# A macaron block (expert layer, linear attention, expert layer): the first dispatch's opening written out to tile 7, tiles 0 and 1 of the second normed on VectorE, picked rows added and loaded at later places

## The chip, the core and the metric

The kernel runs on one core of a Trainium2 chip. A core has five engines, each with its own instruction queue: TensorE (PE in the profile, its weight loads PEld), VectorE (DVE), ScalarE (ACT), GpSimd (POOL) and SyncE (SP, which here only starts DMAs). They wait for each other through semaphores. The metric is the device time of one execution in microseconds; lower is better.

## The reference

x has 32 x 256 tokens of 128 numbers. The same expert layer runs before and after a linear attention:

```python
x = x + 0.5 * ffn(layernorm(x)); x = x + attn(layernorm(x)); x = x + 0.5 * ffn(layernorm(x))

def ffn(x):            # 8 routed experts of inner width 256, 2 picked by each token, and a shared one
    shared = (silu(x @ shared_gate.T) * (x @ shared_up.T)) @ shared_down.T
    probs = sigmoid(x @ router_w.T + routing_bias)
    scores, indices = top_k(probs, 2); scores = scores / sum(scores)
    w[token, indices] += scores
    return shared + sum_e w[:, e] * ((silu(x @ gate_w[e]) * (x @ up_w[e])) @ down_w[e])

def attn(x):           # 16 heads of 8, phi(a) = silu(a) + 1, batches of 256 tokens
    q, k, v = x @ Wq.T + bq, x @ Wk.T, x @ Wv.T + bv
    kv = einsum("bhtd,bhte->bhde", phi(k * scale), v)
    return einsum("bhtd,bhde->bhte", phi(q * scale), kv) @ Wo.T + bo
```

## The kernel before

The 8192 tokens are 16 tiles of 512, and x stays in SBUF. The program has five stages.

**First dispatch** (f = 0). For each tile: the norm on DVE (`norm`: two `BN_STATS` a tile, then a chain of ten small steps a call, `normaliser`), the normed rows on ACT (`send_normalised`, L708, and a copy, `send_second`, L715), a transpose on PE (L943), its high part on ACT (`high`, L678) and low part on DVE (`low`, L1328), the router's logits on PE (L966), the choice of two experts and of a place for each row on DVE (`route`, 26 steps a batch, the first of them L1383; after step 14 it needs `ranks` from PE), and `row_tails` (L1446). Then POOL scatters the tile's rows to DRAM, eight indirect DMAs a tile (L633). Beside it runs the shared expert: `gate_up` on PE (L921 to L923), silu on ACT (L696), `multiply` on DVE (L1334), `down_shared` on PE (L1013), `add_shared` on DVE (L1339). Batches of the first dispatch are tile 0, tile 1, then pairs. The order on each engine is written by hand for batches 0 to 2 (`WRITTEN_OUT = 3`), and after that comes from a loop over batches. In the loop `split_high` and `split_low` (L663, L1344) also split one expert's weights for each of tiles 4 to 8, after three that are written out; `norm` is called in the loop for tiles 8 to 11 at once and for 12 to 15 at once. A tile's send buffer is one of six, so tile t waits for the scatters of tile t - 6. `first_table` and `mixed_constants` stand in batch 4 (tiles 6, 7).

**First slots.** 68 slots of 256 rows: SP loads the rows (`load_rows`, L507, six buffers, so slot n waits for the results of slot n - 6), PE does gate, up and down products, and DVE writes the results (`slot_results`, L1790). POOL scatters them to DRAM, two indirect DMAs a slot (L645). There are 12 result buffers. The picked results of a tile come back by `load_picks` on SP (L527, two buffers, y_pair) and are added to x by two `add_pick` on DVE (L1683), the second with the next norm's statistics. `pick_places` gives the slot at which SP issues the load and the slot at which DVE adds. SP must wait there until all scatters up to that tile's last slot have landed, and its queue runs in order. For f = 0 the load and the first add stand at the same slot number: tile 0 at 40 (last slot 30, `LEAVE` 10), tile 1 at 43, and so on; ten tiles (`LATE = 10`) are added in this stage.

**Middle.** Turns 0 to 17 do the attention of one tile and the second dispatch of another. The six late tiles are added in turns 0, 1, 3, 4, 5, 6. For the second dispatch's norm DVE computes the variance, POOL takes the power (`deviation`, L622), and DVE makes the shift (`shift_rows`, L1317).

**Second slots**, like the first, and a **tail** with the last picks and the stores.

POOL clears five buffers at the start (L610 to L614). PE warms up with 18 products of the identity.

## Time and profile before

| | us |
|---|---|
| median of 3 runs (774.94 to 776.71) | 775.2 |
| the profiled execution | 777.83 |
| its span, first to last instruction | 776.1 |
| dispatch, first slots, middle, second slots, tail (ends at) | 184, 367, 577, 755, 776 |
| PE, DVE, POOL busy | 688.4, 550.5, 539.5 |

A row of the timeline gives the start, the duration, the engine, the line and the tiles; what stands in brackets is how long the engine had waited and for whom. The small DVE steps are dependent on each other and run every 0.2 to 0.26 us though each is busy for 0.16 to 0.23: a DVE at 80% in them is full.

### The profile page before, as it was taken

To read this page: it belongs to the slowest core of one execution; us is meant where nothing else is said; L and a number is where in the kernel's file an instruction comes from. 1 tells how busy PE (TensorE), PEld (TensorE's weight loads), DVE (VectorE), ACT (ScalarE), POOL (GpSimd) and SP (SyncE) were. 2 spreads that over 40 slices of the span, in tenths; PEclk is the share of its full clock that TensorE was granted. 3 is DMA by queue.
4 is the path that set the end of the run, shared out by engine and by line. 5 is a ranking of instruction groups with operands and counts; after the bars stand their busy time and mean duration, and the time that the engine had idled before them with its cause. 6 is when DMAs were issued, how large, how long until landed. Compare 5 with 4: busy or idle time off the path is not lost.

```text
span 776.1 us, 17587 instructions
## 1 busy us (share of the span) xinstructions
PE 688.4 (89%) x4981; PEld 612.8 (79%) x4981; DVE 550.5 (71%) x1842; ACT 469.2 (60%) x865; POOL 539.5 (70%) x569
## 2 busy tenths in 40 slices
PE   5586967969999969999899999999989999999980
PEld 4475766859999969998667777777669999999980
DVE  6686877886555538886679987787787555577772
ACT  3335534525766747686777676766547767777750
POOL 3474777777777777777447676767777777777772
PEclk8588867999999989999999999999999999999995
DMA  9313221143354346554203111111333453567765
GB/s 280 97 52 121 76 65 52 53 121 109 103 161 136 100 118 188 173 179 120 79 27 100 43 42 46 43 42 46 88 101 103 130 163 105 159 188 222 222 195 169
DMA packets 63445, 89.65 MB, mean 116 GB/s; under 512 B 13174, under 2 KB 43768, under 8 KB 63352
## 3 DMA queue, kind: packets, MB, share of 16 engines
q1 hardware_dynamic: 46456, 53.63, 24.6%
q0 software_dynamic: 16896, 34.90, 13.3%
q8 instruction: 44, 0.72, 0.4%
q14 instruction: 49, 0.40, 0.2%
HBM read 46.36 MB, written 42.12 MB: 114 GB/s over the span
## 4 chain that ended last, share of the span: by engine, by line
PE 61%; DVE 13%; DMA 4%; issue 4%; POOL 3%; ACT 1%; SPq 1%; POOLq 0%; DVEq 0%; ACTq 0%
PE y_bank L1119 13%; PE g_bank L921 4%; PE y_bank L1013 4%; PE u_bank L923 4%; PE u_bank L922 4%; PE u_bank L921 4%; PE g_bank L923 4%; PE g_bank L922 4%; PE g_bank L992 3%; PE u_bank L993 2%; POOL x_rows L633 2%; PE route_bank L1073 2%; PE y_bank L1196 2%; DMA send<-x_rows 2%; PE tr_bank L943 2%
## 5 line engine op out<-in xcount | busy, mean ns | idle before, releaser
L633 POOL DMA_INDIRECT x_rows<-send,send_to x256 | 248.9, 972 | 129.5 <-issue 72.5
L645 POOL DMA_INDIRECT y_rows<-send,y_to x272 | 266.5, 980 | 84.6 <-issue 68.4
L1778 DVE TENSOR_TENSOR h<-silu_g,u_bank 128x512 f32<-128x512 f32 x136 | 93.4, 687 | 115.3 <-ACT silu_g L822 109.7
L797 ACT ACTIVATE slot_gu<-w_gu 128x1024 fp32r x130 | 137.7, 1059 | 38.8 <-issue 35.6
L1119 PE MATMUL y_bank<-w_dn,h 128*128 x1088 | 144.4, 276 | 0.8 <-DVE x L1339 0.4
L1119 PEld LDWEIGHTS y_bank<-w_dn,h 128*128 128x128 f32 x1088 | 133.7, 192 | 1.2 <-issue 1.2
L921 PE MATMUL g_bank<-xT_hi,slot_gu 128*128 128x256 f32 x260 | 85.2, 328 | 9.4 <-DVE xT_lo L1769 8.3
L1013 PEld LDWEIGHTS y_bank<-w_dn,h 128*128 128x128 f32 x512 | 65.5, 203 | 26.7 <-issue 26.0
L822 ACT ACTIVATE silu_g<-g_bank 128x512 f32<-128x512 f32 x136 | 79.0, 581 | 8.8 <-PE g_bank L923 8.5
L1013 PE MATMUL y_bank<-w_dn,h 128*128 128x128 f32 x512 | 67.1, 287 | 16.3 <-DVE x L1339 16.3
L696 ACT ACTIVATE silu_g<-g_bank 128x512 f32<-128x512 f32 x64 | 38.0, 597 | 67.8 <-PE u_bank L923 42.4
L922 PE MATMUL u_bank<-xT_lo,slot_gu 128*128 128x256 f32 x260 | 73.3, 282 | 0.0
L921 PE MATMUL u_bank<-xT_hi,slot_gu 128*128 128x256 f32 x260 | 73.3, 282 | 0.0
L923 PE MATMUL u_bank<-xT_hi,slot_gu 128*128 128x256 f32 x260 | 73.3, 282 | 0.0
L922 PE MATMUL g_bank<-xT_lo,slot_gu 128*128 128x256 f32 x260 | 73.1, 281 | 0.0
L923 PE MATMUL g_bank<-xT_hi,slot_gu 128*128 128x256 f32 x260 | 73.1, 281 | 0.0
L921 PEld LDWEIGHTS g_bank<-xT_hi,slot_gu 128*128 128x128 f32 x260 | 49.5, 190 | 13.9 <-DVE xT_lo L1769 12.4
L708 ACT ACTIVATE send<-x,shift,rstd 128x128 f32<-128x128 f32 x128 | 52.5, 482 | 10.3 <-DVE shift L1301 8.0
L1790 DVE TENSOR_TENSOR send<-y_bank,send 128x256 f32<-128x256 f32 x136 | 57.0, 419 | 1.0 <-PE y_bank L1119 0.5
L1683 DVE TENSOR_TENSOR x<-y_pair,x 128x512 f32<-128x512 f32 x64 | 43.9, 686 | 12.6 <-DMA y_pair<-y_rows 12.5
L922 PEld LDWEIGHTS g_bank<-xT_lo,slot_gu 128*128 128x128 f32 x260 | 49.9, 192 | 0.0
L922 PEld LDWEIGHTS u_bank<-xT_lo,slot_gu 128*128 128x128 f32 x260 | 49.5, 190 | 0.0
(258 smaller groups left out, 1478.1 us busy)
## 6 DMA issues: line engine op xcount, KB each, us to landing
send<-x_rows SPq DMA_DIRECT2D x130, 130.0 KB
y_pair<-y_rows SPq DMA_DIRECT2D x32, 512.0 KB
y_rows<-send,y_to POOLq DMA_INDIRECT x272
x<-x_in SPq DMA_DIRECT2D x16, 256.0 KB, 7.3
x_rows<-send,send_to POOLq DMA_INDIRECT x256
out<-x SPq DMA_DIRECT2D x16, 256.0 KB
w_raw<-w_experts SPq DMA_DIRECT2D x15, 256.0 KB, 3.5
x_rows<-pad SPq DMA_DIRECT2D x16, 130.0 KB, 2.3
```

Of the source, the lines that this page charges most:

```text
L633: pool.indirect_dma_start(x_rows, bass.IndirectOffsetOnAxis(ap=send_to[b % SEND_TO_RING][:, w, k:k + 1], axis=0), send[ring_of(f, t)][:, w ...
L645: pool.indirect_dma_start(y_rows, bass.IndirectOffsetOnAxis(ap=y_to[k][:, j:j + 1], axis=0), result_rows(f, s)[:, j, :], None).then_inc(y_ ...
L708: last = act.activation(send[ring_of(f, t)][:, 0, j, 0:P], x_sub(t, j), ACT.Identity, bias=bias, scale=scale)
L797: act.activation(slot_gu[n % 2][:].rearrange("p a n -> p (a n)"), w_gu[:, bass.ds(e, 1)].rearrange("p e a n -> p (e a n)").bitcast(F32), A ...
L822: act.activation(silu_g[n % 2][:], g_bank[n % 2][:], ACT.Silu).then_inc(slot_silu_done, 1)
L921: pe.matmul(bank_ap, w_parts[0], x_parts[0], start=True, stop=False)
L922: pe.matmul(bank_ap, w_parts[0], x_parts[1], start=False, stop=False)
L923: return pe.matmul(bank_ap, w_parts[1], x_parts[0], start=False, stop=True)
L1013: last = pe.matmul(shared_bank[:, s], h[t % 2][c][:, s], w_dn[:, 0, c, :], start=(c == 0), stop=(c == HALVES - 1))
L1119: last = pe.matmul(y_bank[par][:, j * P:(j + 1) * P], h[par][0][:, c * ROWS + j * P:c * ROWS + (j + 1) * P], w_dn[:, bass.ds(e[j % len(e)] ...
L1778: dve.tensor_tensor(h[par][0][:], silu_g[par][:], u_bank[par][:], ALU.mult).then_inc(slot_h_done, 1)
L1790: dve.tensor_tensor(result_rows(f, s), y_bank[n % 2][:, 0:ROWS].rearrange("p (j d) -> p j d", j=JS), row[:, :, WEIGHT:WEIGHT + 1].to_broad ...
```

## The change

The opening is written out to tile 7 (`WRITTEN_OUT = 4`), and in another order: batches 2 and 3 are routed in one piece with `ranks` right after `route`'s half, the silu of tiles 0 to 5 stands further back on ACT. Three splits of weights are in the opening or just behind it instead of six; the others follow two to a batch (`SPLIT_IN`). The norm of tiles 8 to 11 becomes two of two tiles: 8, 9 in the opening, 10, 11 in batch 4. The five clears move from POOL to DVE, four at the start and `pad` into tile 1's routing. Warm-up goes to 15 products. In the slots of f = 0, tile t is added at slot 42 + 3t and loaded at place 45 + 3t; eight tiles instead of ten are added there, and the other eight in turns 0 to 7 of the middle. For f = 1 the places are as before, and the last stores stand earlier in SP's queue. Tiles 0 and 1 of the second dispatch get the whole chain of ten DVE steps instead of DVE, POOL, DVE.

```diff
-LEAVE = (10, 8)
-BETWEEN = 5
-LATE = 10
+LEAVE = (15, 8)
+ADD_LEAVE, BETWEEN = (12, 8), (3, 2)
+LATE = 8
-LATE_TURN = {10: 0, 11: 1, 12: 3, 13: 4, 14: 5, 15: 6}
+LATE_TURN = {t: t - LATE for t in range(LATE, TILES)}
-    calls = [... ((0,), (1,), (2, 3), (4, 5), (6, 7), (8, 9, 10, 11), (12, 13, 14, 15))]
+    calls = [... ((0,), (1,), (2, 3), (4, 5), (6, 7), (8, 9), (10, 11), (12, 13, 14, 15))]
-WARM_UP = 18
-WRITTEN_OUT = 3
+WARM_UP = 15
+WRITTEN_OUT = 4
+SPLIT_IN = {4: (3, 4), 5: (5, 6), 6: (7, 8)}
...
-                loads.append(max(last_slot(f, t) + LEAVE[f], adds[t - Y_RING] + BETWEEN if t >= Y_RING else 0))
-                adds.append(max(loads[t], adds[t - 1] + 2 if t else 0))
+                adds.append(max(last_slot(f, t) + ADD_LEAVE[f], adds[t - 1] + BETWEEN[f] if t else 0,
+                                adds[t - Y_RING] + ROW_RING - 1 if t >= Y_RING else 0))
+                loads.append(adds[t] + LEAVE[f] - ADD_LEAVE[f])
...
             for f in range(2):
-                if f == 1:
-                    for t in range(LAG_G):
-                        deviation(t)
                 for t in range(tiles):
                     ffn_tile(f, t)
...
                 router(f, 3)
+                ranks(f, 2)
                 gate_up_tile(f, 1)
-                ranks(f, 2)
                 down_shared(f, 0)
+                transpose_x((FFN, f, 4))
+                router(f, 4)
+                transpose_x((FFN, f, 5))
+                router(f, 5)
                 gate_up_tile(f, 2)
                 down_shared(f, 1)
...
                 route(f, 1, 0, MASK_STEP)
+                dve.memset(pad[:], 0.0).then_inc(cleared, 1)
                 low((FFN, f, 2))
...
-                multiply_tile(f, 0)
                 route(f, 2, 0, ROUTE_STEPS)
                 row_tails(f, 2)
+                multiply_tile(f, 0)
+                norm(3)
                 multiply_tile(f, 1)
...
                     if attn:
                         add_attention(i)
                         norm_stats((FFN, 1, i))
-                        variance(i)
+                        if i < LAG_G:
+                            normaliser(NORM_OF[(FFN, 1, i)][0], 0, NORM_STEPS)
+                        else:
+                            variance(i)
```

VectorE's order in batch 4 of the first dispatch, behind `mixed_constants` (L1473 before), up to tile 7's products. Before:

```order
277 L1328 TENSOR_TENSOR xT_lo1<-tr_bank,xT_hi1 128x512
278 L1339 SCALAR_TENSOR_TENSOR x<-y_bank0,x 128x512
279 L1334 TENSOR_TENSOR h1_0<-silu_g0,u_bank0 128x512
280 L1334 TENSOR_TENSOR h1_1<-silu_g1,u_bank1 128x512
281 L1339 SCALAR_TENSOR_TENSOR x<-y_bank0,x 128x512
```

After:

```order
279 L1341 TENSOR_TENSOR xT_lo1<-tr_bank,xT_hi1 128x512
280 L1274 BN_STATS stats0<-x 128x6 x4
281 L1295 TENSOR_SCALAR half_var<-stats0 128x8
...
290 L1314 SCALAR_TENSOR_TENSOR shift0<-stats0,rstd0 128x8
291 L1352 SCALAR_TENSOR_TENSOR x<-y_bank0,x 128x512
292 L1347 TENSOR_TENSOR h1_0<-silu_g0,u_bank0 128x512
293 L1347 TENSOR_TENSOR h1_1<-silu_g1,u_bank1 128x512
```

The norm of tiles 10 and 11, eleven rows, now stands ahead of the addition of tile 5's shared result (L1339 before, L1352 now).

ScalarE's order in the opening, from the silu of tile 2 on. Before:

```order
25 L696 ACTIVATE silu_g0<-g_bank0 128x512
26 L696 ACTIVATE silu_g1<-g_bank1 128x512
27 L708 ACTIVATE send4<-x,shift1,rstd1 128x128 x4
28 L678 ACTIVATE xT_hi0<-tr_bank 128x512
29 L708 ACTIVATE send5<-x,shift1,rstd1 128x128 x4
30 L696 ACTIVATE silu_g0<-g_bank0 128x512
31 L696 ACTIVATE silu_g1<-g_bank1 128x512
32 L708 ACTIVATE send0<-x,shift0,rstd0 128x128 x4
```

After:

```order
31 L695 ACTIVATE silu_g0<-g_bank0 128x512
32 L695 ACTIVATE silu_g1<-g_bank1 128x512
33 L719 ACTIVATE score_silu<-score_safe 128x16
34 L707 ACTIVATE send0<-x,shift0,rstd0 128x128 x4
35 L695 ACTIVATE silu_g0<-g_bank0 128x512
36 L695 ACTIVATE silu_g1<-g_bank1 128x512
37 L677 ACTIVATE xT_hi2<-tr_bank 128x512
```

Tiles 4 and 5 are sent ahead of tile 2's silu, and tile 6's normed rows (send0) stand between the silu of tile 2 and that of tile 3.

## Rows read from the trace of the kernel before

**Rows 1.** Busy time by stage: width, PE, PEld, DVE, ACT, POOL, PEclk, DMA share, GB/s.

```profile
0.00:184.00 184.00, 136.85 (x809) 120.47 (x810) 139.74 (x515) 77.41 (x162) 119.44 (x140) 0.81 0.33 103
184.00:367.00 183.00, 174.14 (x1466) 170.70 (x1465) 116.41 (x324) 125.88 (x202) 139.71 (x143) 0.98 0.49 141
367.00:577.00 210.00, 201.05 (x1191) 147.26 (x1190) 170.74 (x674) 140.59 (x305) 139.71 (x144) 1.00 0.18 57
```

**Rows 2.** Timeline of POOL in the first dispatch: start, us, engine, instruction, [wait].

```profile
37.42 0.96 POOL L633 DMA_INDIRECT x_rows<-send,send_to  x1 [3.75 <-DVE number_weight L1435]
77.48 0.96 POOL L633 DMA_INDIRECT x_rows<-send,send_to  x1 [8.92 <-DVE number_weight L1435]
119.48 0.96 POOL L633 DMA_INDIRECT x_rows<-send,send_to  x1 [0.87 <-issue]
```

**Rows 3.** Timelines of DVE and POOL at the start; landing of tiles 1 to 3.

```profile
4.53 3.95 DVE L1282 TENSOR_SCALAR half_var<-stats 128x4 f32<-128x4 f32 x1
6.10 1.83 POOL L611 MEMSET pad<- 128x2080 f32 x1
10.82 0.76 DVE L1261 BATCH_NORM_STATS2 stats<-x 128x6 f32<-128x256 f32 x2
33.29 0.69 DVE L1328 TENSOR_TENSOR xT_lo<-tr_bank,xT_hi 128x512 fp32r<-128x512 f32 x1 [3.11 <-ACT xT_hi L678]
DMA to landing us min/median/max: 4.2/4.5/4.8
```

**Rows 4.** Timeline of DVE: route of batches 3, 4, 5, 8; a norm; shared additions.

```profile
48.93 1.44 DVE L1261 BATCH_NORM_STATS2 stats<-x 128x6 f32<-128x256 f32 x4
52.45 0.68 DVE L1339 SCALAR_TENSOR_TENSOR x<-y_bank,x 128x512 f32<-128x512 f32 x1
69.58 0.22 DVE L1383 TENSOR_TENSOR z_part<-route_bank,bias_b 128x64 f32<-128x64 f32 x1
88.00 0.22 DVE L1383 TENSOR_TENSOR z_part<-route_bank,bias_b 128x64 f32<-128x64 f32 x1
102.96 0.68 DVE L1339 SCALAR_TENSOR_TENSOR x<-y_bank,x 128x512 f32<-128x512 f32 x1
107.57 0.69 DVE L1339 SCALAR_TENSOR_TENSOR x<-y_bank,x 128x512 f32<-128x512 f32 x1 [2.74 <-PE y_bank L1013]
109.38 0.22 DVE L1383 TENSOR_TENSOR z_part<-route_bank,bias_b 128x64 f32<-128x64 f32 x1
157.18 0.20 DVE L1383 TENSOR_TENSOR z_part<-route_bank,bias_b 128x64 f32<-128x64 f32 x1
```

**Rows 5.** Timeline of PE: the down product of tile 6.

```profile
103.78 3.75 PE L1013 MATMUL y_bank<-w_dn,h 128*128 128x128 f32 x16 [7.19 <-DVE x L1339]
```

**Rows 6.** Timeline of DVE in the first slots: results of slots 0, 38, 39, 67; SP's first pick load.

```profile
183.75 0.42 DVE L1790 TENSOR_TENSOR send<-y_bank,send 128x256 f32<-128x256 f32 x1
280.04 0.42 DVE L1790 TENSOR_TENSOR send<-y_bank,send 128x256 f32<-128x256 f32 x1
281.25 0.39 SPq L527 DMA_DIRECT2D y_pair<-y_rows  x1
290.68 0.43 DVE L1790 TENSOR_TENSOR send<-y_bank,send 128x256 f32<-128x256 f32 x1 [0.28 <-PE y_bank L1119]
366.99 0.42 DVE L1790 TENSOR_TENSOR send<-y_bank,send 128x256 f32<-128x256 f32 x1
```

**Rows 7.** Second slots, DVE and SP: results of slot 32, pick load at place 38.

```profile
666.22 0.42 DVE L1790 TENSOR_TENSOR send<-y_bank,send 128x256 f32<-128x256 f32 x1
667.59 0.39 SPq L527 DMA_DIRECT2D y_pair<-y_rows  x1
```

**Rows 8.** Chain of the tail (a pick's flight) and SP's last pick loads.

```profile
759.59 4.33 DMA y_pair<-y_rows
765.61 0.46 SPq L531 DMA_DIRECT2D out<-x  x1
766.50 0.36 SPq L527 DMA_DIRECT2D y_pair<-y_rows  x1
```

**Rows 9.** Timeline of DVE in turn 0 of the middle.

```profile
377.51 0.16 DVE L1317 SCALAR_TENSOR_TENSOR shift<-stats,rstd 128x4 f32<-128x4 f32 x1 [1.17 <-POOL rstd L622]
```

More of the change, by code:

```diff
@@ L74 @@
 POWER_AFTER = 4
-STEPS_OF = [POWER_STEPS if items[0][:2] == (FFN, 1) else NORM_STEPS for items in NORMS]
+STEPS_OF = [POWER_STEPS if items[0][:2] == (FFN, 1) and items[0][2] >= LAG_G else NORM_STEPS for items in NORMS]
 STEPS_BEFORE = [sum(STEPS_OF[:q]) for q in range(len(NORMS) + 1)]
@@ L553, in _ @@
                 loads = [t for t in range(tiles) if load_place(f, t) < slots]
-                stores = [t for t in range(tiles) if first_add(f, t) + LEAVE[f] - 3 < slots] if f else []
+                stores = [t for t in range(tiles) if first_add(f, t) + ROW_RING - 1 < slots] if f else []
                 if f == 0:
@@ L567, in _ @@
                     for t in stores:
-                        if first_add(f, t) + LEAVE[f] - 3 == s:
+                        if first_add(f, t) + ROW_RING - 1 == s:
                             store_tile(t)
-                for t in range(len(loads), tiles):
-                    load_picks(f, t)
-                    if f and t - Y_RING >= len(stores):
-                        store_tile(t - Y_RING)
-            for t in range(tiles - Y_RING, tiles):
+                if f == 0:
+                    for t in range(len(loads), tiles):
+                        load_picks(f, t)
+            stored_tiles = len(stores)
+            for t in range(len(loads), tiles):
+                load_picks(1, t)
+                while t < tiles - Y_RING and stored_tiles < t:
+                    store_tile(stored_tiles)
+                    stored_tiles += 1
+            for t in range(stored_tiles, tiles):
                 store_tile(t)
@@ L746, in dispatch @@
                 high((FFN, f, 3))
+                silu_tile(f, 0)
                 send_second(f, 2)
                 send_second(f, 3)
+                route_silu(f, 2)
                 silu_tile(f, 1)
-                route_silu(f, 2)
-                split_high(1)
-                silu_tile(f, 2)
                 send_normalised(f, 4)
@@ L778, in dispatch @@
                             silu(f * tiles + ts[1], c)
+                    for e in SPLIT_IN.get(b, ()):
+                        split_high(e)
                     for t in ts:
-                        if 1 <= t < EXPERTS:
-                            split_high(t)
                         if t == tiles - 3:
@@ L1705, in dispatch @@
                 low((FFN, f, 3))
-                multiply_tile(f, 0)
                 route(f, 2, 0, ROUTE_STEPS)
                 row_tails(f, 2)
+                multiply_tile(f, 0)
+                norm(3)
                 multiply_tile(f, 1)
-                norm(3)
                 add_shared(f, 0)
+                low((FFN, f, 4))
+                low((FFN, f, 5))
+                route(f, 3, 0, ROUTE_STEPS)
+                row_tails(f, 3)
                 multiply_tile(f, 2)
+                add_shared(f, 1)
                 norm(4)
-                add_shared(f, 1)
-                low((FFN, f, 4))
                 multiply_tile(f, 3)
-                low((FFN, f, 5))
+                add_shared(f, 2)
+                low((FFN, f, 6))
+                multiply_tile(f, 4)
+                low((FFN, f, 7))
+                add_shared(f, 3)
+                norm(5)
+                multiply_tile(f, 5)
+                add_shared(f, 4)
                 padding_constants()
-                add_shared(f, 2)
-                for t in range(1, 4):
-                    split_low(t)
+                for e in range(1, 3):
+                    split_low(e)
                 for b in range(WRITTEN_OUT, len(BATCHES[f])):
@@ L1750, in dispatch @@
                         table_piece(f, "dispatched")
+                    for e in SPLIT_IN.get(b, ()):
+                        split_low(e)
                     for t in ts:
-                        if 1 <= t < EXPERTS:
-                            split_low(t)
                         if t == tiles - 3:
@@ L1860, in _ @@
             last_set.then_inc(cleared, 1)
+            dve.memset(nobody_pad, 0.0)
+            dve.memset(passed[:], 0.0)
+            dve.memset(single[:], 0.0)
+            dve.memset(cell_value[:], 0.0).then_inc(cleared, 1)
             def constants():
```

55 lines of the change are left out of this document (29 added, 26 removed).

## The prediction, made before the changed kernel was run

> **What bounds the kernel now.** I read the busy time by stage first [rows 1]. In the first dispatch PE works for 136.85 of 184 us at a mean granted clock of 0.81, DVE for 139.74, POOL for 119.44, so no engine is full over the whole. In the slots PE works for 174.14 of 183 and paces them; in the middle PE again, 201.05 of 210. So a step off PE's path in the slots or the middle is worth little, and one in the dispatch what the wait that ends last there gives. Second, the timelines of POOL and DVE in the dispatch. POOL waits 3.75 us ahead of tile 1, 8.92 us ahead of batch 3 (tile 4) and 0.87 ahead of batch 5 [rows 2]; each wait is for DVE's routing. DVE routes batch 3 from 69.58, batch 4 from 88.00, batch 5 from 109.38 and the last, 8, from 157.18 [rows 4], and slot 0's results are at 183.75 [rows 6] at the end of DVE's row of work behind that last routing, while POOL is still scattering. So from batch 4 on DVE's list sets the stage's end, with PE's answers in it: the addition at 107.57 waited 2.74 us for a down product that took 3.75 us and had itself waited 7.19 for DVE's addition at 102.96 [rows 4, 5]. Third, the slots. Results come every 2.53 us (slot 38 at 280.04 less slot 0 at 183.75, by 38), but slot 39 comes 10.64 us behind slot 38 [rows 6]: the pick load stands at place 40 of SP's queue, waits for all scatters to slot 30, goes at 281.25, and the row loads behind it are late. The cost is 10.64 - 2.53 = **8.1 us**. From slot 39 to 67 it is 76.31 us, 28 slots of 2.53 are 70.8, so the picks of ten tiles cost 5.5 more.
>
> **The start and the opening.** POOL's clears keep DVE's `half_var` for 3.95 us (POOL's `pad`, 1.83 us, lies in it) [rows 3]. The Trainium skill ("SBUF — State Buffer", "Who interferes with whom") says that DVE and GpSimd take one port pair in turns, and that row agrees. On DVE the clears can't meet POOL's. But the norm of tile 1, now at 10.82, needs tiles that land 4.2 to 4.8 us after their issue at 3.73, so at 8.0 to 8.5: I take **2.5 us** off for tile 0's routing. `pad` on DVE I cost by POOL's row, 1.83; it goes into the 3.11 us that DVE waits ahead of 33.29 [rows 3], so nothing. The skill ("VectorE: DVE Perf Modes", "Zero memsets can be issued as uint32 (trn2)") counts one cycle for each f32 element; that would be 2.2 us as an estimate, and hidden too.
>
> POOL's waits ahead of tile 1 and tile 4 [rows 2] then mostly go: tile 1 starts at about 34, batch 2 at 44, batch 3 at 65 for 77.48. That gain of 12 us lasts only if batch 4 is routed as much earlier. I laid DVE's new order out by hand with the durations of before. Ahead of route(4) DVE must still make the products of tiles 2 to 5 (1.3 each), the additions 1 to 4 (0.68 [rows 4]), norms 4 to 7, the low parts of 6 and 7 and two splits, and it waits some 2.2 us for the silu of tile 3 (ScalarE has tile 6's normed rows ahead of it, the second order fence) and some 2.2 for the high part of a split. Route(4) starts at 87 to 90, before at 88.00 [rows 4]. So POOL gets a new wait of **12 to 15 us** ahead of tile 6, which eats its gain, and the dispatch stands at this point where it stood.
>
> **Behind route(4).** The norm of tiles 10 and 11 is now ahead of the addition of tile 5, for which PE's down product of tile 6 waits (the first order fence). A norm of two tiles is 52.45 - 48.93 = 3.5 us [rows 4]. Before, the norms of 8 to 11 were in one call behind this; one more chain of ten steps (about 2.0 us of the 3.5) is added, and all 3.5 are moved onto this chain. Three splits move into batches 5 and 6, about 1.5 us of DVE. Sum 5.0, for DVE's end. PE meanwhile idles longer, so stays at the lower of its two levels (1.2 GHz) where a down product takes 3.75 us [rows 5], against about 2.0 at 2.4 GHz; one more product at that speed gives 1.5. I take **+6.5 for slot 0** (183.75 to about 190.3). Bounds: -1, if all goes into DVE's waits for PE such as the 2.74, plus what the start gave; +9 with the late route(4) and slow products.
>
> **The first slots.** At place 45 SP arrives with slot 39's results, about 290, and the scatters to slot 30 have landed at about 281.2 (where SP was let go before [rows 6]) plus 5 for POOL's later x scatters: 286.5. It has 3.8 us in hand, so the stall of **8.1 goes**. POOL doesn't bound the slots: two scatters take 2.54 us a slot, the same as PE, but it stays some 9 us ahead of where a result buffer is needed.
>
> Against that, the load is now issued one slot ahead of the addition. For f = 1 the load at place 38 goes 0.95 us behind slot 32's results (666.22 + 0.42, 667.59) [rows 7], and a pick takes 4.33 us in the tail [rows 8]. By the same rule the rows of tile 0 land 0.43 + 0.95 + 4.33 = 5.7 us behind slot 39, and DVE wants them about 2.53 + 2.25 = 4.8 behind it, so it waits 0.9 us for each of eight tiles. In the slots row loads and scatters share the queues: between 4.33 and 5.6 (0.9 to 2.2 of wait) I take 1.2. The work of an addition itself lies beside PE in this stage (DVE is busy for 116.41 of 183 us [rows 1]), so I take the wait as the cost: 8 x 1.2 = 9.6, less the 5.5 of before, **+4.1**. Bounds: no wait and 0.55 an addition as before, 4.4 - 5.5 = -1.1; wait and addition both in full, 8 x 2.75 - 5.5 = +16.5. The skill ("DMA: Bandwidth & Descriptors", "Anatomy of one DMA — SWDGE (gpsimd) path") fits a transfer at 2.0 us plus bytes over 436 GB/s, an estimate of 3.2 us for 512 KB: no wait at all, a sum some 5 us lower. The row of 4.33 in a quiet tail speaks against it.
>
> **Middle and tail.** Turns 2 and 7 get an addition of two tiles' parts that they did not have, and none goes from the others, but PE is full there and DVE has 170.74 of 210 [rows 1]. Turns 0 and 1 have ten DVE steps of 0.2 where DVE waited 1.17 us for POOL's power [rows 9]: 2.0 for 1.5. I count **+1.5** for the stage, from -1 to +4. In the tail the load of the last pick goes without the store ahead of it (765.61 and 766.50 [rows 8]): **-0.7**.
>
> **Sum.** +6.5 - 8.1 + 4.1 + 1.5 - 0.7 = +3.3. Span 776.1 to 779.4. The profiled execution took 777.83, 1.7 more than its span and 2.6 more than the median of 775.2; the sum is a difference and so carries over: 775.2 + 3.3 = **778.5**.
>
> **Rivals.** A change of 0.3% (2.3 us) is about what a measurement of this kernel can tell from no change.
>
> *B, faster.* DVE's moved work is taken up in its waits for PE: route(4) comes early with batch 3, the norm of 10 and 11 fills the 2.74 us wait and PE's 7.19 [rows 4, 5] shrinks by what the opening won. Slot 0 at 183 to 184: 0 - 8.1 + 4.1 + 1.5 - 0.7 = -3.2, 772; with picks at their lower bound, 767. For it speaks that the wait of 8.92 [rows 2] shows the chain of DVE and PE was loose there; against it, the rows of small steps are close to full. Chance 0.25.
>
> *C, the picks cost more, slower.* Place: DVE in slots 40 to 64, where the wait for y_pair holds back that slot's results and so PE's next bank. It decides from a flight above about 5.6 us: at 6.9 the wait is 3.5 a tile, eight tiles +28, of which PE's and DVE's slack takes half: +14 against the 9.6 counted in the forecast and the additions in part besides (+5): 788. For it speaks that a slot has 2 scatters and a row load on the same queues (DMA share 0.49 [rows 1]), against it the 4.33. Chance 0.12.
>
> *D, SP's stall stays, slower.* POOL's new wait ahead of tile 6 grows past the 15 us and is not given back, so y scatters start over 4 us later against slot 0 than before; then SP stands at place 45 by the surplus, at most the old 8.1: 778.5 + 3 to 8, about 784. Chance 0.08.
>
> *E, nothing moves:* slot 0 only 3 to 4 us later, as part of the norm hides, all else as in the sum: 775.3. Chance 0.2.
>
> The forecast itself, 776.5 to 782, has 0.35. Range: 770 to 787 leaves out most of C and little of B. Faster by over 0.3% (under 772.9): most of B, **0.24**. Within: E and the lower edge of the forecast, **0.28**. Slower: the rest, **0.48**.
>
> **What would show it.** In the profile of the changed kernel: `half_var` at 0.2 us and the norm of tile 1 at 8.0 to 8.5; a POOL wait of 12 to 15 us ahead of the scatter of tile 6; route of batch 4 at 87 to 90, of batch 8 at 163, slot 0 at 190. If slot 0 is at 184, the middle term was wrong and B holds. Slot 39 should be 2.5 behind slot 38, with eight DVE waits of 0.9 to 2.2 us for y_pair; waits of 3 and more are C, a gap at SP's pick load is D. Slot 67 at 368 (before 366.99 [rows 6]). The stage of the middle should keep its 210 us within 4.

## The result

The changed kernel takes 784.91 us in the median (781.22 to 786.21) against 775.21 (774.94 to 776.71): slower, a ratio of 1.0093 with a 95% interval of [1.0062, 1.0125]. A second measurement beside other executions of the kernel before gave 783.91 against 776.64, 1.009 [1.0058, 1.0122]. So the medians are 9.7 and 7.3 us apart: under 1% both times, and both intervals lie clear of 1. The profiled execution has a span of 783.5 us, 7.4 more than before.

The two traces, stage by stage. "Before" is rows 4, 6 and 7; the times are the starts of rows of DVE.

| | before | after | change |
|---|---|---|---|
| route of batch 4 | 88.00 | 93.21 | +5.2 |
| results of slot 0 | 183.75 | 192.38 | +8.63 |
| slot 38 to slot 39 | 10.64 | 2.54 | -8.10 |
| slot 39 to slot 67 | 76.31 | 81.19 | +4.88 |
| slot 67 to the first of the second slots | 216.67 | 219.32 | +2.65 |
| second slots | 171.41 | 171.95 | +0.54 |
| from there to the end | 21.0 | 19.8 | -1.2 |
| span | 776.1 | 783.5 | +7.4 |

Rows of the changed kernel's timelines that answer to the rows of before. First the start (to [rows 3]): start, us, engine, line, tiles, and in brackets the wait.

```profile
3.55 0.77 DVE L1274 BATCH_NORM_STATS2 stats<-x 128x6 f32<-128x256 f32 x2
...
4.35 0.28 DVE L1295 TENSOR_SCALAR half_var<-stats 128x4 f32<-128x4 f32 x1
...
8.69 0.77 DVE L1274 BATCH_NORM_STATS2 stats<-x 128x6 f32<-128x256 f32 x2 [1.63 <-DMA x<-x_in]
...
28.11 1.79 DVE L1715 MEMSET pad<- 128x2080 f32 x1 [0.38 <-issue]
```

`half_var` takes 0.28 us for 3.95, the norm of tile 1 is at 8.69 for 10.82, and `pad` costs DVE 1.79.

POOL in the dispatch (to [rows 2]):

```profile
33.89 0.97 POOL L635 DMA_INDIRECT x_rows<-send,send_to  x1 [2.64 <-DVE number_weight L1448]
...
68.18 0.97 POOL L635 DMA_INDIRECT x_rows<-send,send_to  x1 [4.01 <-DVE number_weight L1448]
...
102.29 0.96 POOL L635 DMA_INDIRECT x_rows<-send,send_to  x1 [14.04 <-DVE number_weight L1448]
...
127.47 0.97 POOL L635 DMA_INDIRECT x_rows<-send,send_to  x1 [4.97 <-DVE number_weight L1448]
```

The waits ahead of tiles 1 and 4 shrank from 3.75 and 8.92 to 2.64 and 4.01, and a new one of 14.04 us stands ahead of tile 6, with 4.97 ahead of tile 8 for 0.87.

DVE and PE from the end of the opening to slot 0 (to [rows 4 to 6]):

```profile
57.98 0.23 DVE L1396 TENSOR_TENSOR z_part<-route_bank,bias_b 128x64 f32<-128x64 f32 x1 [1.97 <-PE route_bank L971]
...
65.28 0.23 DVE L1429 TENSOR_TENSOR place<-y_bank,filled 128x64 f32<-128x64 f32 x1 [2.80 <-PE y_bank L983]
...
74.84 1.28 DVE L1347 TENSOR_TENSOR h<-silu_g,u_bank 128x512 f32<-128x512 f32 x2 [2.19 <-ACT silu_g L695]
...
80.87 0.69 DVE L1347 TENSOR_TENSOR h<-silu_g,u_bank 128x512 f32<-128x512 f32 x1 [1.80 <-ACT silu_g L695]
...
83.94 1.44 DVE L1274 BATCH_NORM_STATS2 stats<-x 128x6 f32<-128x256 f32 x4
...
92.60 0.69 DVE L1357 TENSOR_TENSOR w_gu<-w_raw,w_gu 128x512 fp32r<-128x512 f32 x1 [2.21 <-ACT w_gu L662]
...
93.21 0.22 DVE L1396 TENSOR_TENSOR z_part<-route_bank,bias_b 128x64 f32<-128x64 f32 x1
...
107.95 1.41 DVE L1274 BATCH_NORM_STATS2 stats<-x 128x6 f32<-128x256 f32 x4
...
111.33 0.68 DVE L1352 SCALAR_TENSOR_TENSOR x<-y_bank,x 128x512 f32<-128x512 f32 x1
...
115.94 0.69 DVE L1352 SCALAR_TENSOR_TENSOR x<-y_bank,x 128x512 f32<-128x512 f32 x1 [2.75 <-PE y_bank L1017]
...
117.75 0.22 DVE L1396 TENSOR_TENSOR z_part<-route_bank,bias_b 128x64 f32<-128x64 f32 x1
...
166.31 0.20 DVE L1396 TENSOR_TENSOR z_part<-route_bank,bias_b 128x64 f32<-128x64 f32 x1
...
192.38 0.42 DVE L1810 TENSOR_TENSOR send<-y_bank,send 128x256 f32<-128x256 f32 x1
```

```profile
43.31 0.80 PE L925 MATMUL g_bank<-xT_hi,w_gu 128*128 128x512 f32 x1 [3.48 <-DVE h L1347]
...
112.16 1.83 PE L1017 MATMUL y_bank<-w_dn,h 128*128 128x128 f32 x7 [7.40 <-DVE x L1352]
```

DVE waits again and again in the opening: for the ranks (2.80), for silus (2.19, 1.80), for the high part of a split (2.21). PE waits 3.48 us for the products of tile 0, and later 7.40 us for the addition of tile 5.

Part of this is the one execution and not the order. The stretch from 76 to 80 us in this profile and in a second one of the same kernel (`after_again`, below): width, PE, PEld, DVE, ACT, POOL busy, then PE's granted clock as a share of full speed, DMA share, GB/s.

```profile
76.00:80.00 4.00, 4.00 (x12) 3.17 (x11) 2.01 (x4) 1.91 (x5) 3.08 (x4) 0.57 0.19 61
76.00:80.00 4.00, 4.00 (x31) 3.73 (x30) 2.09 (x4) 2.49 (x6) 3.08 (x4) 1.00 0.16 50
```

At the lower clock PE's products for tile 4 are late, and DVE waits 1.06 and 1.80 us for their silus; in the second profile it waits 0.59 and 0.71. From the routing of batch 0 to that of batch 4 it is 79.1 us here and 77.4 there, 71.8 before.

The first slots (to [rows 6, 7]), DVE and SP's queue, one pick of eight shown whole, and two more waits:

```profile
288.70 0.42 DVE L1810 TENSOR_TENSOR send<-y_bank,send 128x256 f32<-128x256 f32 x1
...
291.24 0.42 DVE L1810 TENSOR_TENSOR send<-y_bank,send 128x256 f32<-128x256 f32 x1
...
292.60 0.39 SPq L529 DMA_DIRECT2D y_pair<-y_rows  x1
...
296.98 0.69 DVE L1696 TENSOR_TENSOR x<-y_pair,x 128x512 f32<-128x512 f32 x1 [0.67 <-DMA y_pair<-y_rows]
...
305.92 0.69 DVE L1696 TENSOR_TENSOR x<-y_pair,x 128x512 f32<-128x512 f32 x1 [1.74 <-DMA y_pair<-y_rows]
...
324.50 0.73 DVE L1696 TENSOR_TENSOR x<-y_pair,x 128x512 f32<-128x512 f32 x1 [2.26 <-DMA y_pair<-y_rows]
...
372.43 0.42 DVE L1810 TENSOR_TENSOR send<-y_bank,send 128x256 f32<-128x256 f32 x1
```

No gap behind slot 38, and DVE waits for `y_pair` at each of the eight first additions: 0.67, 1.74, 1.90, 2.26, 0.81, 1.74, 1.69 and 1.70 us, 12.5 in all. From the issue of such a load to its addition it is 3.8 to 4.7 us.

### The profile page after: what moved, and what is told of

The parts are those of the page before. It is cut to its first block, busy times and chain, and to the rows that moved or that the text cites. A ratio compares the mean times of both kernels' runs of the same rounds, so it can differ in the third digit from the quotient of the medians.

```text
span 783.5 us, 17597 instructions
## 1 busy us (share of the span) xinstructions
PE 689.1 (88%) x4975; PEld 612.8 (78%) x4975; DVE 553.8 (71%) x1873; ACT 469.9 (60%) x865; POOL 532.9 (68%) x562
## 4 chain that ended last, share of the span: by engine, by line
PE 64%; DVE 19%; DMA 5%; issue 5%; ACT 3%; POOL 2%; SPq 1%; POOLq 0%; DVEq 0%; ACTq 0%
PE y_bank L1132 13%; PE y_bank L1017 5%; PE g_bank L925 5%; PE u_bank L926 4%; PE u_bank L927 4%; PE u_bank L925 4%; PE g_bank L927 4%; PE g_bank L926 4%; DMA y_pair<-y_rows 3%; PE g_bank L996 3%; PE u_bank L997 3%; PE tr_bank L947 2%; PE y_bank L1209 2%; PE route_bank L1086 2%; DVE stats L1274 2%
## 5 line engine op out<-in xcount | busy, mean ns | idle before, releaser
L1798 DVE TENSOR_TENSOR h<-silu_g,u_bank 128x512 f32<-128x512 f32 x136 | 93.3, 686 | 111.1 <-ACT silu_g L826 107.7
L826 ACT ACTIVATE silu_g<-g_bank 128x512 f32<-128x512 f32 x136 | 79.1, 582 | 9.7 <-PE g_bank L927 9.0
```

The lines of the kernel that those rows point to most:

```text
L826: act.activation(silu_g[n % 2][:], g_bank[n % 2][:], ACT.Silu).then_inc(slot_silu_done, 1)
L1798: dve.tensor_tensor(h[par][0][:], silu_g[par][:], u_bank[par][:], ALU.mult).then_inc(slot_h_done, 1)
```

## The parts, each alone

Four kernels came first: three that each have one part of the change, and the changed kernel with its additions moved.

**The places of the picked rows alone** (`picks_only`), on the kernel before:

```diff
-LEAVE = (10, 8)
-BETWEEN = 5
-LATE = 10
+LEAVE = (15, 8)
+ADD_LEAVE, BETWEEN = (12, 8), (3, 2)
+LATE = 8
-LATE_TURN = {10: 0, 11: 1, 12: 3, 13: 4, 14: 5, 15: 6}
+LATE_TURN = {t: t - LATE for t in range(LATE, TILES)}
```

(and the three lines of `pick_places`).

> The kernel before with the new places of the picked rows alone (adds at slot 42 + 3t, loads at place 45 + 3t, eight tiles in the slots, eight in turns 0 to 7); dispatch, clears and norms as before. Theory (the effects of the parts add up): slot 0 at 183.8, no gap behind slot 38 (2.5 us for 10.64), slot 39 at 282.5, then 81 us to slot 67 (76.3 before) with eight DVE waits for y_pair of 0.7 to 2.3: slot 67 at 363.7, 3.2 earlier than before. Of the 2.65 that the middle grew in the changed kernel one half or all is here: median 773 to 775.5. Rival (SP's stall was only moved): POOL is as early as before but SP reaches place 45 8 us earlier than in the changed kernel, 1.4 us after the scatters of slot 30 landed by my sum; if the landing is later, a gap of 1 to 4 us stays behind slot 38 or 39 and the median is 775 or more.

Measured: 778.89 us (776.56 to 783.13) against 775.74, ratio 1.0049 [1.0026, 1.0072]. The slots did as expected: slot 0 at 181.26, 2.49 us from slot 38 to 39, 80.46 to slot 67 at 360.92, 6.1 us earlier than before. Of these 6.1 only 3.6 are the slots' (179.66 us from slot 0 to 67 for 183.24); slot 0 was 2.5 us earlier already, which the edit doesn't touch. But the middle took 224.33 us for 216.67, far over both expectations. The rows of the seam, DVE first and then PE:

```profile
373.77 0.16 DVE L1318 SCALAR_TENSOR_TENSOR shift<-stats,rstd 128x4 f32<-128x4 f32 x1 [3.50 <-POOL rstd L623]
...
374.33 1.22 PE L1184 MATMUL y_bank<-attn_raw,kv_sb 128*128 128x128 f32 x4 [3.35 <-DVE kv_sb L1851]
```

and PE's granted clock there (width, PE, PEld, DVE, ACT, POOL busy, then the clock, as a share of full speed, DMA share, GB/s):

```profile
365.00:370.00 5.00, 5.00 (x33) 3.89 (x33) 4.09 (x9) 3.02 (x6) 3.78 (x5) 1.00 0.31 87
370.00:375.00 5.00, 1.65 (x8) 1.20 (x8) 0.74 (x4) 2.83 (x8) 3.10 (x4) 0.81 0.31 111
375.00:380.00 5.00, 4.31 (x13) 2.78 (x13) 1.54 (x4) 3.13 (x8) 0.00 (x0) 0.50 0.01 3
380.00:385.00 5.00, 5.00 (x19) 3.97 (x19) 4.17 (x15) 0.20 (x1) 1.02 (x1) 0.50 0.36 107
385.00:390.00 5.00, 5.00 (x27) 3.84 (x26) 2.15 (x12) 4.76 (x11) 0.00 (x0) 0.83 0.00 0
```

DVE waits 3.50 us for POOL's power. POOL ends the scatters of the results at 372.65, 11.7 us behind slot 67 (before 9.2), because the slots were shortened and POOL was not. PE waits 3.35 for DVE, and then its clock stands at 0.50, the lower of its two levels (1.2 GHz), for some ten microseconds. Turn 0 takes 9.49 us for 7.16 and turn 2 15.11 for 10.80. So this part alone turns its gain of 3.6 us in the slots into a loss. The rival on SP's margin is out: no gap is left.

**The opening alone** (`opening_only`): the changed kernel with `pick_places`, `LATE`, `LATE_TURN` and the norms of tiles 0 and 1 put back as they were.

```diff
-LEAVE = (15, 8)
-ADD_LEAVE, BETWEEN = (12, 8), (3, 2)
-LATE = 8
+LEAVE = (10, 8)
+BETWEEN = 5
+LATE = 10
...
-                        if i < LAG_G:
-                            normaliser(NORM_OF[(FFN, 1, i)][0], 0, NORM_STEPS)
-                        else:
-                            variance(i)
+                        variance(i)
```

> The changed kernel with the places of the picked rows, LATE and the norms of tiles 0 and 1 of the second as before: the opening, the clears and the splits alone. Theory: slot 0 at 192.4 (8.6 later), POOL's first y scatter at 209.5 (201.3 before), so the gap behind slot 38 stays at 7 to 8 us: median 775.2 + 8 = 783. Rival (PE ahead of POOL gives the loss back in the stall): the gap shrinks to 3 or less since the slots are later against the scatters, median 779.

Measured: 781.99 us, 1.0084 [1.0057, 1.0112]. Slot 0 at 189.46, the gap behind slot 38 still 9.71 us, POOL's first result scatter at 206.12. The loss in the dispatch goes through to the end; the rival, that PE being late against POOL would take it back in SP's stall, falls: POOL is later too, by 4.8 us where slot 0 is later by 5.7, and the gap shrinks by that 0.9 alone.

**The norms of tiles 0 and 1 alone** (`norms01_only`), on the kernel before:

```diff
-                if f == 1:
-                    for t in range(LAG_G):
-                        deviation(t)
...
-                        variance(i)
+                        if i < LAG_G:
+                            normaliser(NORM_OF[(FFN, 1, i)][0], 0, NORM_STEPS)
+                        else:
+                            variance(i)
```

> The kernel before with one edit: tiles 0 and 1 of the second dispatch's norm take all ten steps on DVE, POOL's two powers are gone. Theory (it is nearly free): turns 0 and 1 together 0 to 1 us longer, median 775.2 to 776.2. Rival (this is the 2.65 us that the middle grew in the changed kernel): median 777.9.

Measured: 780.03 us (776.0 to 784.47), 1.0058 [1.0034, 1.0082]: dearer than either expected. The profile is of an execution of 776.15 us, one of the two fastest of the ten, so it can't show what the median paid for. In it the middle takes 219.46 us for the 216.67 of before and the 216.55 of `opening_only`. Turn 0 is at 7.61 for 7.16, as worked out, turn 1 at 14.93 for 13.27 and turn 3 at 14.06 for 13.21. PE waits 3.04 us for DVE's mask in turn 1 (1.24 before), and its granted clock is 0.83 between 385 and 395:

```profile
386.86 0.19 PE L974 MATMUL route_bank<-mask,before 128*128 128x40 bf16 x1 [3.04 <-DVE mask L1400]
```

```profile
380.00:385.00 5.00, 3.82 (x24) 2.88 (x24) 4.49 (x20) 3.31 (x7) 0.00 (x0) 1.00 0.33 105
385.00:390.00 5.00, 2.80 (x10) 0.95 (x10) 4.31 (x25) 3.12 (x9) 0.00 (x0) 0.83 0.00 0
390.00:395.00 5.00, 5.00 (x30) 4.37 (x31) 3.38 (x13) 2.22 (x5) 1.94 (x2) 0.83 0.04 13
```

The changed kernel has the same wait of 3.04 us, and its clock stayed at 1.00 in the profile shown. So what this part costs differs from execution to execution with the clock; that is read from two profiles, and why the clock fell in one and not in the other stays open, and with it the cause of the 780.03.

**Additions one slot later** (`adds_at_43`), on the changed kernel:

```diff
-ADD_LEAVE, BETWEEN = (12, 8), (3, 2)
+ADD_LEAVE, BETWEEN = (13, 8), (3, 2)
```

With `LEAVE` at 15 the load of tile t stays at place 45 + 3t.

> The changed kernel with each of the eight additions one slot later (43 + 3t), the loads where they are (45 + 3t). Theory (DVE's waits for y_pair are the flight less one slot): the eight waits of 0.7 to 2.3 us, 12.5 in all, become nothing, slots 39 to 67 take 72 to 76 us for 81.2, the time is 5 to 9 us below the changed kernel, 776 to 780. Rival (the time of the picks is DMA contention or DVE's work, and the waits only show it): 79 us or more for the 28 slots, time within 2 us of the changed kernel.

Measured: 778.32 us, 1.0024 [1.0006, 1.0042] against before, 5 to 7 us less than the changed kernel. No DVE wait for `y_pair` is left and slot 39 to 67 takes 73.61 us for 81.19. The term of the picks is thereby shown: it was DVE waiting for a flight that had only one slot. So 12.5 us of waiting had cost 7.6. Of these, 3 are lost again in the middle (222.28), where PE's clock is 0.50 from 380 to 385. POOL now ends 19.5 us behind slot 67, but that isn't what it hangs on: `norm_behind_add` (below) has the same middle with POOL ending 12.3 behind.

## The opening and the norm, taken apart

**The norm behind the addition** (`norm_behind_add`), on the changed kernel:

```diff
-                    if b + 2 < len(BATCHES[f]) and NORM_OF[(FFN, f, BATCHES[f][b + 2][0])][1] == 0:
-                        norm(NORM_OF[(FFN, f, BATCHES[f][b + 2][0])][0])
                     if b > 0:
                         add_shared(f, ts[0] - 1)
+                    if b + 2 < len(BATCHES[f]) and NORM_OF[(FFN, f, BATCHES[f][b + 2][0])][1] == 0:
+                        norm(NORM_OF[(FFN, f, BATCHES[f][b + 2][0])][0])
```

> The changed kernel with one swap in DVE's loop over batches: the norm of a later pair or four stands behind the addition of the tile before (tile 5 in batch 4) instead of ahead of it. Theory (the norm of tiles 10 and 11 holds PE's down product of tile 6, which then runs late at the low clock): route of batch 5 comes 2 to 3.5 us sooner behind that of batch 4 (24.5 in the changed kernel, 21.4 before), slot 0 2 to 4 us sooner, median 2 to 4 us below the changed kernel. Rival (DVE's list is full there, and it is its length that counts, not its order): the step from route to route stays at 24 to 24.5 and slot 0 within 1 us.

Measured: 779.01 us, 1.0052 [1.003, 1.0074], 5 to 6 us below the changed kernel by the medians and 3 by the ratios to the kernel before. Rows of DVE and PE (to 107.95 to 117.75 and PE's 112.16 above):

```profile
90.46 0.22 DVE L1396 TENSOR_TENSOR z_part<-route_bank,bias_b 128x64 f32<-128x64 f32 x1
...
105.21 0.68 DVE L1352 SCALAR_TENSOR_TENSOR x<-y_bank,x 128x512 f32<-128x512 f32 x1
...
105.81 1.41 DVE L1274 BATCH_NORM_STATS2 stats<-x 128x6 f32<-128x256 f32 x4
...
110.36 0.69 DVE L1352 SCALAR_TENSOR_TENSOR x<-y_bank,x 128x512 f32<-128x512 f32 x1
...
112.24 0.21 DVE L1396 TENSOR_TENSOR z_part<-route_bank,bias_b 128x64 f32<-128x64 f32 x1
```

```profile
106.04 1.83 PE L1017 MATMUL y_bank<-w_dn,h 128*128 128x128 f32 x7 [5.43 <-DVE x L1352]
```

The addition of tile 5 is now 14.8 us behind route(4) instead of 18.1, PE's down product follows it at once, and DVE's wait of 2.75 for that product is gone, since the norm lies in it. Batch 4 to 5 takes 21.8 us for 24.5, 5 to 6 takes 17.4 for 20.7, slot 0 is at 183.50. So it is the order, not the length of DVE's list: the rival falls. Part of what is won is lost in the middle again (222.27 us for 219.3), whose program is that of the changed kernel; PE's granted clock is 0.50 from 380 to 385 us, and 1.00 there in both profiles of the changed kernel.

**The products of tile 0 ahead of batch 2** (`multiply0_early`), on the changed kernel:

```diff
                 low((FFN, f, 3))
+                multiply_tile(f, 0)
                 route(f, 2, 0, ROUTE_STEPS)
                 row_tails(f, 2)
-                multiply_tile(f, 0)
                 norm(3)
```

> The changed kernel with the two products of tile 0 (DVE) ahead of batch 2's routing, where they stood before, instead of behind it. Theory (they keep PE's banks and PE idles 3.48 us ahead of the gate and up products of tile 1, and all of the opening's DVE waits follow from PE being late): batch 2 is routed 1.3 us later, route of batch 3 (57.98 in the changed kernel) comes no later, route of batch 4 2 to 4 us sooner than 93.2, slot 0 2 to 4 sooner. Rival (the opening is late because of batch 3's routing in one piece, 7.3 us ahead of the products of tiles 2 to 5 that PE and ACT wait for): route of batch 4 moves by less than 1 us.

Measured: 781.08 us, 1.0091 [1.0056, 1.0125]; by the ratio no difference from the changed kernel can be told, by the profile the opening is shorter. Batch 2 is routed at 35.76, not 1.3 us later as expected: the products fit into a wait. Its start is the same as in the profile shown (route of batch 0 at 14.14 and 14.07), so the places can be compared: route of batch 3 at 56.18 for 57.98, of batch 4 at 89.11 for 93.21, slot 0 at 188.91 for 192.38. But the profile shown is the slowest of the changed opening, with the low clock at 76 to 80 us. Counted from the routing of batch 0, that of batch 4 comes after 75.0 us here, after 79.1, 77.4, 77.3 and 77.6 in the four profiles of the changed opening, and after 71.4 to 73.0 in six of the old one. So the opening costs 5 to 7 us, and these two products are 2.4 of them at a like clock, up to 4.1 against the profile shown. At slot 0 only 1.4 us are left of it (174.8 us behind batch 0's routing, for 176.2 in `after_again`). The rest may lie with batch 3's early routing, with the silus put back, or with PE's clock, which is 0.62 to 0.67 from 30 to 60 us in every profile of the changed opening, this one too, and 0.77 to 0.83 in the old one; none of these was tried by itself.

## The start is a race

**The clears alone** (`clears_only`), on the kernel before:

```diff
-            pool.memset(nobody_pad, 0.0).then_inc(pool_cleared, 1)
-            pool.memset(pad[:], 0.0).then_inc(pool_cleared, 1)
-            pool.memset(passed[:], 0.0).then_inc(pool_cleared, 1)
-            pool.memset(single[:], 0.0).then_inc(pool_cleared, 1)
-            pool.memset(cell_value[:], 0.0).then_inc(pool_cleared, 1)
...
+            dve.memset(nobody_pad, 0.0)
+            dve.memset(passed[:], 0.0)
+            dve.memset(single[:], 0.0)
+            dve.memset(cell_value[:], 0.0).then_inc(cleared, 1)
```

> The kernel before with the five clears on DVE, nothing else. Theory (race at the start): half_var 0.2 us in every profile, route of batch 0 at 13 to 14 (16.18 in the profile shown of before, 13.1 and 13.3 in two others with POOL's clears), and no difference in time that can be measured, median within 1.5 us of before, since the later dispatch varies by 2 us and more anyway. Rival (the clears were worth the 2.5 us of the prediction, or cost their 1.8 us on DVE): the median 2 us below before, or 2 above.

Measured: 775.33 us, 0.9987 [0.9967, 1.0006]: no difference. The 3.95 us of `half_var` [rows 3] stand in one of the three profiles with POOL's clears. Here are DVE and POOL in `picks_only`, whose start is that of the kernel before, clears on POOL and all:

```profile
3.59 0.76 DVE L1262 BATCH_NORM_STATS2 stats<-x 128x6 f32<-128x256 f32 x2 [2.60 <-DMA x<-x_in]
...
4.38 0.24 DVE L1283 TENSOR_SCALAR half_var<-stats 128x4 f32<-128x4 f32 x1
...
4.55 1.63 POOL L611 MEMSET y_pair<- 128x1820 f32 x1
...
8.70 0.77 DVE L1262 BATCH_NORM_STATS2 stats<-x 128x6 f32<-128x256 f32 x2
```

Tile 0 landed 0.14 us earlier, `half_var` started at 4.38, before POOL's clear at 4.55, and took 0.24 us; in the profile of before it started at 4.53, POOL's clear at 4.54, and it was held 3.95 us, until the last of the five clears ended. In `norms01_only` it started at 4.24 and took 0.39. So DVE and POOL do exclude each other, as the Trainium skill ("SBUF — State Buffer", "Who interferes with whom") says, and here a tenth of a microsecond in a landing decides whether batch 0 is routed at 16.18 or at 13.27. With the clears on DVE it is routed between 12.87 and 14.85, so the start moves by 2 us without that race too. The start was a fact of one execution, and I priced it as a fact of the kernel.

**The changed kernel once more** (`after_again`), unaltered:

> The changed kernel unaltered, once more, for a second profile and more executions. Theory (the start is a race, not a gain: DVE's half_var is held for 4 us only in those executions of the kernel before in which tile 0 lands after POOL has begun its clears): slot 0 at 190 to 192.5 again, the time 7 to 9 us above the kernel before. Rival (the first measurement caught a slow set of executions): the time within 4 us of the kernel before.

Measured: 783.91 us, 1.009 [1.0058, 1.0122]; slot 0 at 189.43, 2.54 us from slot 38 to 39, 82.38 to slot 67, the middle 219.31. The rival falls. With it there are several profiles of each opening:

| | batch 4 routed | slot 0 |
|---|---|---|
| old opening (before, `picks_only`, `norms01_only`, `clears_only`) | 88.0, 85.4, 86.1, 85.7 | 183.8, 181.3, 179.1, 181.7 |
| new opening (changed, `opening_only`, `adds_at_43`, `after_again`) | 93.2, 90.7, 92.5, 90.6 | 192.4, 189.5, 191.8, 189.4 |

The means differ by 5.4 us at batch 4 and by 9.3 at slot 0. Two kernels of the next section have the old opening too, `no_opening` and `best2`, with batch 4 at 85.7 and 86.0 and slot 0 at 179.0 and 179.1; with them the differences are 5.6 and 10.1.

One dispatch program thus takes different times, and PE's granted clock goes with them. From batch 4's routing to slot 0 three profiles of the old opening (before, `picks_only`, `clears_only`) take 95.8 to 96.0 us at a mean clock of 0.84, and three (`norms01_only`, `no_opening`, `best2`) 93.0 to 93.3 at 0.89. The new opening takes 98.7 to 98.8 at 0.88 (`after_again`, `opening_only`), 99.3 at 0.86 and 99.2 at 0.83.

## What of the change is worth having

**All but the opening** (`no_opening`): the kernel before with the picks' places, the norms of tiles 0 and 1, and the clears.

```diff
+            dve.memset(nobody_pad, 0.0)
...
+LEAVE = (15, 8)
+ADD_LEAVE, BETWEEN = (12, 8), (3, 2)
+LATE = 8
...
+                        if i < LAG_G:
+                            normaliser(NORM_OF[(FFN, 1, i)][0], 0, NORM_STEPS)
```

> The kernel before with the new places of the picked rows, the norms of tiles 0 and 1 of the second on DVE, and the clears on DVE; the opening, splits and first norms as before. Theory (the parts belong together: the picks' places alone lost 3.5 us of DVE's wait for POOL's power and then 12 us at the lower clock in turns 0 and 1): slot 0 at 179 to 181.5, slot 67 at 361, middle 219 to 220 us for 224.3, median 771 to 774, below the kernel before. Rival (the middle is set by POOL, which is still scattering when the slots end early): the middle stays at 223 or more and the median at 776 to 779 as with the picks' places alone.

Measured: 772.79 us in the median (771.55 to 780.16), ratio 1.0005 [0.9976, 1.0035]. Six executions lie at 771.6 to 773.1, four at 776.7 to 780.2. The middle is 220.69 us, not the 224.33 of the picks alone: with DVE doing the whole norm, nothing waits for POOL's power. Another 2.3 us of the difference to `picks_only` lie in the dispatch, which the norms don't touch (slot 0 at 178.99 for 181.26). Two parts that each lose alone (1.0049 and 1.0058) are even together, with the clears, which alone make no difference.

**And the additions one slot later** (`best2`): as `no_opening`, with

```diff
-ADD_LEAVE, BETWEEN = (12, 8), (3, 2)
+ADD_LEAVE, BETWEEN = (13, 8), (3, 2)
```

> As no_opening, with each addition in the first slots one slot later (43 + 3t). Theory (the waits for y_pair go, as in the changed kernel with the same edit, where slots 39 to 67 took 73.6 us): slot 67 at 353 to 354, then a middle of 222 since POOL ends its scatters 19 us behind slot 67, median 765 to 769. Rival (POOL's scatters pace the whole from there and take back what the slots win): slot 67 as said, but a middle of 226 or more, median 771 to 775.

Measured: 766.81 us, 0.9909 [0.9876, 0.9943]: faster than both kernels. Slot 0 at 179.08, slot 39 to 67 in 73.11, slot 67 at 350.80, the middle 222.34. Slot 67 came earlier than the 353 to 354 expected.

**And the norms behind the additions** (`best3`): as `best2`, with the swap of `norm_behind_add`:

```diff
-                    if b + 2 < len(BATCHES[f]) and NORM_OF[(FFN, f, BATCHES[f][b + 2][0])][1] == 0:
-                        norm(NORM_OF[(FFN, f, BATCHES[f][b + 2][0])][0])
                     if b > 0:
                         add_shared(f, ts[0] - 1)
+                    if b + 2 < len(BATCHES[f]) and NORM_OF[(FFN, f, BATCHES[f][b + 2][0])][1] == 0:
+                        norm(NORM_OF[(FFN, f, BATCHES[f][b + 2][0])][0])
```

> The fastest so far (opening as before, clears on DVE, additions at 43 + 3t, loads at 45 + 3t, norms of tiles 0 and 1 of the second on DVE) with the norms of tiles 8 to 11 and 12 to 15 behind the addition of the tile before. Theory (a norm ahead of that addition holds PE's down product; the swap won 2.7 and 3.3 us between routes in the changed kernel): the steps of 21.2 and 19.5 us between the routes of batches 4, 5 and 6 become 18 or less in sum 4 to 5 us shorter, slot 0 at 175, and 1 to 3 us of that reach the end since POOL, not DVE, has the seam: 764 to 766. Rival (POOL's x scatters pace the dispatch): slot 0 at 178 or later, median as before the edit, 766.8.

Measured: 765.35 us (762.86 to 768.49), 0.9861 [0.9818, 0.9905], the lowest median of all; from `best2` with 765.98 to 768.64 it can't be told apart by four executions of each. Slot 0 at 175.48, as expected, 3.6 us earlier than in `best2`, of which 1.5 are the start (batch 0 routed at 13.09 for 14.59). In `best4`, with the same dispatch, slot 0 is at 178.19, which is the rival's mark; so what the swap is worth in this kernel is not shown. The steps between the routes I had put wrong: 4 to 5 is unchanged (21.5 for 21.2, its norm stands in batch 3), 3 to 4 went from 18.4 to 17.5 and 5 to 6 from 19.5 to 17.6.

**Late tiles without turn 2** (`best4`): as `best3`, with

```diff
-LATE_TURN = {t: t - LATE for t in range(LATE, TILES)}
+LATE_TURN = {t: t - LATE + (t >= LATE + 2) for t in range(LATE, TILES)}
```

> As best3, with tiles 10 to 15 added in turns 3 to 8 of the middle instead of 2 to 7. Theory (turn 3 to 4 took 15.2 us for 13.2 since an addition stands in turn 2 too, and the norm of tiles 8 to 11 in turn 3): the middle is 1.5 to 2 us shorter than in best3. Rival (the 15.2 us follow from the scatters on POOL): the same middle, one longer turn only elsewhere.

Measured: 768.41 us, 0.9892 [0.9857, 0.9927], not faster than `best3`, and the middle 223.82 us for 222.51. Turn 3 fell as the theory has it (13.96 us against 14.60 in `best3`, 15.22 in `best2`), and turns 1 and 2 took 14.41 and 10.75 for 15.15 and 13.09. But turns 4 and 5 took 13.95 and 14.30 for 11.89 and 12.27, and turns 8 and 9 took 14.95 and 13.71 for 11.30 and 12.24. The theory falls; what lengthens those turns was not followed further.

## Why the prediction was right, and where its sizes were off

The forecast was slower by 3.3 us, to 778.5, in a range of 770 to 787; it came to 784.91, slower by 9.7, and by 7.3 when measured again. The direction held, and so did the mechanisms of the norm, the stall and the picks; the opening, which the sum had at nothing, failed.

In spans it is +7.4 for +3.3. By terms that is 8.6 for 6.5 at slot 0, -8.1 for -8.1, 4.9 for 4.1, 2.65 for 1.5, -1.2 for -0.7, and 0.5 for the second slots, which had no term: slot 0 carries half of the miss. There is luck in how near slot 0's term came, for the sum had the whole loss behind batch 4's routing, and 5.2 of the 8.6 stand ahead of it. With the opening as predicted the profile shown would be some 2.2 us slower than before (7.4 less 5.2, an estimate), at the edge of what I had called telling from no change.

- *The start, 2.5 us off.* Right in the profile shown (route of batch 0 2.1 us sooner), wrong as a property of the kernel: a race, shown by `picks_only`, `norms01_only` and `clears_only`. The norm of tile 1 stands at 8.69, not 8.0 to 8.5; it waits 1.63 us for its tile.
- *The opening.* The step "Route(4) starts at 87 to 90" failed: 90.6 to 93.2, 5.4 us later than the old opening's mean. POOL starts tile 1 at 33.89 for 34 and batch 3 at 68.18 for 65. Its new wait ahead of tile 6 was put at 12 to 15 and is 14.04, and the two waits of 2.2 us that I had named are there (2.19 and 2.21). I left out PE: it idles 3.48 us because the products of tile 0 moved behind batch 2's routing, and DVE then waits 2.80 for the ranks (1.85 in `multiply0_early`). DVE's waits of 1.06 and 1.80 for silus go with PE's low clock at 76 to 80 us and are not in `after_again`. My list of DVE's work named norms 4 to 7; that of tiles 8 and 9 stands there too (83.94), as the norm of tiles 8 to 11 did before. Apart from waits for x, DVE waited 22.9 us up to batch 4's routing for 15.0 before. `multiply0_early` gives 2.4 to 4.1 back; the cause of the rest is open. I had also read POOL's wait of 0.87 ahead of batch 5 as one for DVE; the row names no one ("issue").
- *Behind route(4): +5.0 and 1.5 for a product at the low clock, 6.5.* The two profiles shown give 8.63 - 5.21 = 3.4, at mean granted clocks of 0.84 and 0.83; profiles at 0.88 and 0.89 give 98.8 less 93.0 to 93.3, some 5.6. So the term is too high by 1 to 3 us, and the mechanism right: batch 4 to 5 went from 21.38 to 24.54, and that is gone with `norm_behind_add`, which needs 93.0 us at 0.89. My reason had a misreading in it: before, the norm of tiles 8 to 11 didn't stand behind this routing but ahead of it (BN_STATS at 78.5, route at 88.00). The splits cost next to nothing where they went: batches 5 and 6 together take 35.1 and 33.8 us in two profiles of the changed kernel, for 34.6. The down product of tile 6 took 3.75 us before as well, so the one more at the low clock is not seen there. The whole term for slot 0 was thus 6.5 and came to 8.6 by the profiles shown, 9.3 to 10.1 by the means; my upper bound of +9 was too near.
- *SP's stall, -8.1.* -8.10. POOL's first scatter of results was later by 8.2 us instead of 5, slot 0 by 8.6, and the margin sufficed.
- *The picks, +4.1.* +4.88, and near by two errors that offset each other. The wait of 1.2 a tile was 1.56, so my rule (the waits in full, less 5.5) would have given 12.5 - 5.5 = 7.0. But only 7.6 of the 12.5 us reached the slots, and eight additions that wait for nothing still cost 2.8 (73.61 in `adds_at_43`, less 28 slots of 2.53). The estimate of 3.2 us for a flight was from a fit for DMAs that GpSimd issues; these are issued by SyncE and took 3.8 to 4.7 us. Nor do row loads and scatters seem to share a queue, as I had it: the profile of before lists two, q1 with 53.6 MB and q0 with 34.9, and 528 scatters of some 65 KB are 35 MB, an estimate.
- *The middle, +1.5 (-1 to +4).* +2.65; turn 0 +0.45 as worked out. The rest is a turn longer by 2 where the norm of tiles 8 to 11 stands (turn 3, 15.19 for 13.21), and rows of the same kind moved about. The two profiles shown have PE's clock at 1.00 in the first 60 us behind slot 67; where it is 0.89 to 0.94 there, the middle takes 222.3 to 224.3 us.
- *The tail, -0.7.* -1.2. The last wait for picked rows fell from 1.05 us to 0.24, as meant. The rest is within what the tail varies by: it takes 19.4 us in `norms01_only` and 20.9 in `clears_only`, both with the stores as before.

The rivals. B (slot 0 at 184) did not come, nor E. C did not come: its sign was waits of 3 us and more, and the longest was 2.26, the upper edge of the forecast's own. D did not happen. Of the other signs, route of batch 8 came at 166.31 for 163 and slot 67 at 372.43 for 368. None of the rivals was what then ruled the experiments: that one program meets PE's lower clock in one execution and not in the next, in the dispatch and at the seam between slots and middle.

## What to carry to other kernels

An engine that two others wait for must be laid out with them: moving DVE's products behind a routing looked free on DVE, and it left PE idle for 3.48 us and cost 2.4 us or more by batch 4. A long independent step, here a norm, belongs behind the instruction that releases PE, where it fills the wait for PE's answer. And a price taken from a single execution that hangs on two engines meeting within a tenth of a microsecond should be looked for in a second profile first. The same holds for the change itself: of what two profiles differ by, part was PE's granted clock and not the edit.
